# First cross attention: keys and values prepared three batches ahead, four stack slots

### What is the reference?

```python
def _L0_xattn_ref(latent_q, input_kv, W_Q, W_K, W_V, W_O, ...):
    lat = layer_norm(latent_q, ln_lat_g, ln_lat_b)
    inp = layer_norm(input_kv, ln_in_g, ln_in_b)
    Q = (lat @ W_Q).reshape(B, Lq, H, dqk)
    K = (inp @ W_K).reshape(B, Lkv, H, dqk)
    V = (inp @ W_V).reshape(B, Lkv, H, dv)
    scale = 1.0 / np.sqrt(dqk).astype(np.float32)
    attn = jnp.einsum('bqhd,bkhd->bhqk', Q, K) * scale
    attn = jax.nn.softmax(attn, axis=-1)
    out = jnp.einsum('bhqk,bkhd->bqhd', attn, V).reshape(B, Lq, V_CH)
    return out @ W_O

x = _layernorm(x + _L0_xattn_ref(x, ctx_768, ...), axis=-1)
```

### What does the change do?

The keys and values of a batch are prepared three iterations ahead (two before), with four slots of `kstack` and `vx` (three before). Statistics and normalisation of the context run four ahead (three before), those of the latents eight (seven before). The prologue also prepares batch 2. SyncE's order of context loads, key stacks and query stacks is written anew for the new lead.

```diff
--- before.py
+++ after.py
@@ -564,7 +564,9 @@
     (1, 0): [("val", 1), ("out", 0)], (1, 1): [("out", 1), ("zstats", 0)], (1, 2): [("val", 2), ("out", 2), ("normctx", 0)], (1, 3): [("norm", 0), ("znorm", 0)],
 }
 QSTEPS1 = {(0, 1, 3): [("turnx", 0)], (1, 0, 2): [("query", 0)], (1, 0, 3): [("query", 1)], (1, 1, 0): [("querymid", 0)]}
-ZLEAD = 7
+ZLEAD = 8
+KLEAD1 = 3
+KSLOTS1 = KLEAD1 + 1
 
 
 def beside1(b, hg, slot):
@@ -574,7 +576,7 @@
     if bb < B:
         found.append(("head", bb, 4 * hh + slot))
     for name, i in STEPS1[hg, slot]:
-        ahead = {"turn": 2, "key": 2, "keymid": 2, "val": 2, "stats": 3, "normctx": 3, "zstats": ZLEAD, "znorm": ZLEAD, "out": -1, "norm": -1}[name]
+        ahead = {"turn": KLEAD1, "key": KLEAD1, "keymid": KLEAD1, "val": KLEAD1, "stats": KLEAD1 + 1, "normctx": KLEAD1 + 1, "zstats": ZLEAD, "znorm": ZLEAD, "out": -1, "norm": -1}[name]
         if 0 <= b + ahead < B:
             found.append((name, b + ahead, i))
     if b // G + 1 < B // G:
@@ -610,8 +612,8 @@
         cx, cT = sb("cx", [128, 2, 3, DC]), sb("cT", [CK, 2, 2, S])
         kpieces, krest = sb("kpieces", [128, 2, C, 3, SP1], BF16), sb("krest", [128, C, S])
         qpieces, qrest = sb("qpieces", [128, C, 3, GT], BF16), sb("qrest", [128, C, GT])
-        kstack, qstack = sb("kstack", [96, 3, 2, 8, SP1], BF16), sb("qstack", [96, 2, 2, 8, GT], BF16)
-        vx = sb("vx", [128, 3, 3, D])
+        kstack, qstack = sb("kstack", [96, KSLOTS1, 2, 8, SP1], BF16), sb("qstack", [96, 2, 2, 8, GT], BF16)
+        vx = sb("vx", [128, KSLOTS1, 3, D])
         shift, dshift = sb("shift", [T, 2, 8]), sb("dshift", [T, 4, 4 * T], BF16)
         pT = sb("pT", [128, 3, 3, 4 * T])
         oT, rec, o, onT = sb("oT", [128, 4, T]), sb("rec", [T, 8]), sb("o", [T, D]), sb("onT", [128, C, T])
@@ -632,7 +634,7 @@
         done = {r: sem(f"{r}_done") for r in depth}
         cx_in = [sem("cx_in0"), sem("cx_in1")]
         w_in, const_in, consts_made, pads_made = sem("w_in"), sem("const_in"), sem("consts_made"), sem("pads_made")
-        stack_in = [sem(f"stack_in{i}") for i in range(3)]
+        stack_in = [sem(f"stack_in{i}") for i in range(KSLOTS1)]
         kp_out, qp_out = [sem("kp_out0"), sem("kp_out1")], sem("qp_out")
         qstack_in = [sem("qstack_in0"), sem("qstack_in1")]
         k_high, k_mid, k_low = sem("k_high"), sem("k_mid"), sem("k_low")
@@ -720,11 +722,11 @@
 
                 def head(b, h):
                     if h == 0:
-                        pe.wait_ge(stack_in[b % 3], 96 * (b // 3 + 1))
+                        pe.wait_ge(stack_in[b % KSLOTS1], 96 * (b // KSLOTS1 + 1))
                         if b % G == 0:
                             pe.wait_ge(qstack_in[b // G % 2], 96 * (b // G // 2 + 1))
                     p, signal = claim("pa", ("head", b, h))
-                    mm(p[0:T, 0:S], qstack[:, b // G % 2, 0, h, b % G * T:(b % G + 1) * T], kstack[:, b % 3, 0, h, 0:S],
+                    mm(p[0:T, 0:S], qstack[:, b // G % 2, 0, h, b % G * T:(b % G + 1) * T], kstack[:, b % KSLOTS1, 0, h, 0:S],
                        start=True, stop=True).then_inc(signal, 1)
 
                 def scores(b, hg, j):
@@ -737,7 +739,7 @@
                     for u in range(4):
                         h = 4 * hg + u
                         for i in range(2):
-                            last = mm(p[0:J, u * T:(u + 1) * T], kstack[:, b % 3, i, h, j0:j0 + J], qstack[:, b // G % 2, i, h, b % G * T:(b % G + 1) * T],
+                            last = mm(p[0:J, u * T:(u + 1) * T], kstack[:, b % KSLOTS1, i, h, j0:j0 + J], qstack[:, b // G % 2, i, h, b % G * T:(b % G + 1) * T],
                                       start=False, stop=True, skip_group_check=True)
                     last.then_inc(signal, 1)
 
@@ -751,7 +753,7 @@
                     p = banks["po"][0]
                     for u in range(4):
                         h = 4 * hg + u
-                        mm(p[32 * u:32 * u + 32, hg * T:(hg + 1) * T], vx[0:J, b % 3, j, 32 * h:32 * h + 32], pT[0:J, d % 3, j, u * T:(u + 1) * T],
+                        mm(p[32 * u:32 * u + 32, hg * T:(hg + 1) * T], vx[0:J, b % KSLOTS1, j, 32 * h:32 * h + 32], pT[0:J, d % 3, j, u * T:(u + 1) * T],
                            start=(j == 0), stop=(j == 2), skip_group_check=True)
                     for u in range(4):
                         last = mm(p[32 * u:32 * u + 32, (2 + hg) * T:(3 + hg) * T], ones32[0:J, :], pT[0:J, d % 3, j, u * T:(u + 1) * T],
@@ -808,6 +810,11 @@
                 key(1, 1)
                 for i in range(3):
                     val(1, i)
+                turn(2)
+                key(2, 0)
+                key(2, 1)
+                for i in range(3):
+                    val(2, i)
                 for h in range(8):
                     head(0, h)
                 for u in range(2 * B):
@@ -836,14 +843,14 @@
                     s = b % 2
                     sync.wait_ge(k_low, 2 * b + 2)
                     if b >= 2:
-                        sync.wait_ge(stack_in[(b - 2) % 3], 96 * ((b - 2) // 3 + 1))
+                        sync.wait_ge(stack_in[(b - 2) % KSLOTS1], 96 * ((b - 2) // KSLOTS1 + 1))
                     sync.dma_start(kp[s].rearrange("c s p n -> p c s n"), kpieces[:, s]).then_inc(kp_out[s], 16)
-                    if b >= 3:
-                        wait_full(sync, ("scores", b - 3, 1, 2))
+                    if b >= KSLOTS1:
+                        wait_full(sync, ("scores", b - KSLOTS1, 1, 2))
                     sync.wait_ge(kp_out[s], 16 * (b // 2 + 1))
                     for half, row, piece in KLOADS:
-                        dst_rows = kstack[:, b % 3, half].rearrange("p (c h) n -> p c (h n)", c=C)
-                        sync.dma_start(dst_rows[row:96:3], kp[s, :, piece].rearrange("c (d h) n -> d c (h n)", h=4)).then_inc(stack_in[b % 3], 16)
+                        dst_rows = kstack[:, b % KSLOTS1, half].rearrange("p (c h) n -> p c (h n)", c=C)
+                        sync.dma_start(dst_rows[row:96:3], kp[s, :, piece].rearrange("c (d h) n -> d c (h n)", h=4)).then_inc(stack_in[b % KSLOTS1], 16)
 
                 def store_queries(g):
                     sync.wait_ge(q_low, g + 1)
@@ -866,17 +873,19 @@
                 store_queries(0)
                 for part in range(2):
                     stack_queries(0, part)
-                stack_keys(1)
-                load_cx(3)
-                for b in range(2, B):
+                for b in range(1, KLEAD1):
+                    load_cx(b + 2)
                     stack_keys(b)
-                    if b + 2 < B:
-                        load_cx(b + 2)
-                    g, part = (b - 2) // G + 1, (b - 2) % G - 1
+                load_cx(KLEAD1 + 2)
+                for b in range(KLEAD1, B):
+                    stack_keys(b)
+                    g, part = (b - KLEAD1) // G + 1, (b - KLEAD1) % G - 1
                     if g < B // G and part in (0, 1):
                         if part == 0:
                             store_queries(g)
                         stack_queries(g, part)
+                    if b + 3 < B:
+                        load_cx(b + 3)
 
             @block.scalar
             def _(act):
@@ -899,7 +908,7 @@
                         elif name == "val":
                             what, J = ("val", b, i), JT[i][1]
                             wait_full(act, what)
-                            fn(vx[0:J, b % 3, i, :], bank_of(what)[0:J, 0:D], ACT.Copy).then_inc(done_of(what), 1)
+                            fn(vx[0:J, b % KSLOTS1, i, :], bank_of(what)[0:J, 0:D], ACT.Copy).then_inc(done_of(what), 1)
                         elif name == "turnx":
                             what = ("turnx", b, 0)
                             wait_full(act, what)
@@ -926,6 +935,7 @@
                 do([("turn", 0, 0), ("key", 0, 0), ("key", 0, 1), ("keymid", 0, 0), ("keymid", 0, 1)])
                 do([("turnx", 0, 0), ("query", 0, 0), ("query", 0, 1), ("querymid", 0, 0), ("val", 0, 0), ("val", 0, 1), ("val", 0, 2)])
                 do([("turn", 1, 0), ("key", 1, 0), ("key", 1, 1), ("keymid", 1, 0), ("keymid", 1, 1), ("val", 1, 0), ("val", 1, 1), ("val", 1, 2)])
+                do([("turn", 2, 0), ("key", 2, 0), ("key", 2, 1), ("keymid", 2, 0), ("keymid", 2, 1), ("val", 2, 0), ("val", 2, 1), ("val", 2, 2)])
                 for u in range(2 * B):
                     b, hg = divmod(u, 2)
                     if u >= 3:
@@ -982,6 +992,7 @@
                 pool.wait_ge(const_in, 32)
                 do([("stats", 0, 0), ("zstats", 0, 0), ("zstats", 1, 0), ("zstats", 2, 0), ("zstats", 3, 0), ("keymid", 0, 0), ("keymid", 0, 1)])
                 do([("stats", 1, 0), ("querymid", 0, 0), ("stats", 2, 0), ("zstats", 4, 0), ("zstats", 5, 0), ("zstats", 6, 0), ("keymid", 1, 0), ("keymid", 1, 1)])
+                do([("stats", 3, 0), ("zstats", 7, 0), ("keymid", 2, 0), ("keymid", 2, 1)])
                 for hg in range(2):
                     diagonal(0, hg)
```

(1 more changed line is left out.)

### Where does the old version spend its time?

The page is one execution under the profiler, slowest core; times in us unless marked ns, Lnnn a source line. Parts: engine busy times, 40 slices in busy tenths (PEclk is TensorE's granted clock), DMA queues, the critical chain, the costliest instruction groups (busy, mean ns, idle before and its releaser), DMA issues. The chain is left out here.

```text
span 1682.2 us, 30994 instructions
## 1 busy us (share of the span) xinstructions
PE 1414.4 (84%) x12234; PEld 1046.3 (62%) x12234; DVE 857.2 (51%) x1884; ACT 694.7 (41%) x1324; POOL 485.4 (29%) x625
## 2 busy tenths in 40 slices
PE   5889885579878786873998939999999599999998
PEld 3656653356555554442665625666666499999998
DVE  2476684454445343561455535656566354444446
ACT  5665622233223232541333214555555354444442
POOL 3343442232223221232555423332332111111112
PEclk8587566697689888776899868999999799999999
DMA  5431103342333321004333054444432310001001
GB/s 161 109 91 52 45 2 113 110 137 72 100 109 88 110 87 61 3 1 127 89 89 89 1 142 129 138 126 123 133 112 84 102 38 26 26 26 39 26 1 40
DMA packets 88898, 132.85 MB, mean 79 GB/s; under 512 B 10315, under 2 KB 71118, under 8 KB 88242
## 3 DMA queue, kind: packets, MB, share of 16 engines
q1 hardware_dynamic: 83826, 126.12, 25.1%
q10 hardware_dynamic: 4928, 4.74, 0.9%
HBM read 94.82 MB, written 35.82 MB: 78 GB/s over the span
## 5 line engine op out<-in xcount | busy, mean ns | idle before, releaser
L2610 DVE TENSOR_TENSOR m_hid_lo<-m_hid,m_hid_hi 128x400 fp32r<-128x400 f32 x144 | 95.4, 662 | 172.5 <-ACT m_hid_hi L2496 167.4
L2211 DVE TENSOR_REDUCE c_shift<-c_pa 100x1 f32<-100x361 f32 x256 | 133.6, 530 | 73.7 <-PE c_pa L1936 71.1
L2142 ACT ACTIVATE c_pT<-c_pb,c_colbias 128x400 f32<-128x400 f32 (+1 forms) x192 | 114.0, 594 | 94.0 <-PE c_pb L1948 93.5
L2492 ACT ACTIVATE m_hid<-m_up 128x400 f32<-128x400 f32 x144 | 72.7, 506 | 167.0 <-PE m_up L2430 164.0
L2442 PE MATMUL m_down<-m_w_hi,m_hid_hi 128*128 128x256 f32 (+1 forms) x468 | 130.9, 280 | 0.7 <-DVE m_hid_lo L2610 0.7
L2442 PE MATMUL m_down<-m_w_hi,m_hid_lo 128*128 128x256 f32 (+1 forms) x468 | 130.8, 279 | 0.0
L2442 PE MATMUL m_down<-m_w_lo,m_hid_hi 128*128 128x256 f32 (+1 forms) x468 | 130.6, 279 | 0.0
L1009 DVE TENSOR_REDUCE c_shift<-c_pa 100x1 f32<-100x361 f32 x128 | 67.0, 528 | 101.1 <-PE c_pa L727 101.0
L2508 POOL TENSOR_TENSOR m_w_lo<-m_raw,m_w_hi 128x1024 fp32r<-128x1024 f32 x18 | 43.3, 2405 | 260.5 <-ACT m_w_hi L2479 260.5
L727 PE MATMUL c_pa<-c_kstack,c_qstack 96*100 96x361 bf16 x128 | 49.4, 392 | 66.1 <-DMA c_kstack<-c_kp 40.1
L1936 PE MATMUL c_pa<-c_kstack,c_qstack 97*100 97x361 bf16 x256 | 85.4, 339 | 12.1 <-DMA c_qstack<-c_qp 12.1
(11 more groups left out here) (294 smaller groups left out, 3636.6 us busy)
## 6 DMA issues: line engine op xcount, KB each, us to landing
c_kstack<-c_kp SPq DMA_DIRECT2D x192, 181.0 KB, 3.2
c_kp<-c_kpieces SPq DMA_DIRECT2D x32, 543.0 KB, 4.1
s_qstack<-s_qp SPq DMA_DIRECT2D x48, 200.0 KB, 3.8
s_kstack<-s_kp SPq DMA_DIRECT2D x48, 200.0 KB, 3.7
c_qstack<-c_qp SPq DMA_DIRECT2D x48, 200.0 KB, 3.5
m_raw<-in_experts SPq DMA_DIRECT2D x18, 512.0 KB, 3.6
s_qp<-s_qpieces SPq DMA_DIRECT2D x8, 600.0 KB, 3.5
s_kp<-s_kpieces SPq DMA_DIRECT2D x8, 600.0 KB, 5.1
```

The costliest lines, as they stand in the source:

```text
L2142: fn(pT[0:J, u % 3, j, :], bank_of(what)[0:J, 0:GT], ACT.Exp, bias=colbias[0:J, j, b:b + 1], scale=0.25).then_inc(done["pb"], 1)
L2211: v.tensor_reduce(shift[:, b % 2, h:h + 1], bank_of(("head", b, h))[0:T, 0:S], AX, ALU.max).then_inc(done["pa"], 1)
L2492: fn(hid[:, u % 3, :], up_banks[u % 4][:, 0:GT], ACT.Silu).then_inc(hid_made, 1)
L2610: v.tensor_tensor(hid_lo[:, e % 2, f, g * GT:(g + 1) * GT], hid[:, n % 3, :], hid_hi[:, e % 2, f, g * GT:(g + 1) * GT].bitcast(F32), ALU.s ...
```

### What were the times without the change?

| what | us |
|---|---|
| time, median of 3 runs | 1693.76 (1681.2 to 1695.42) |
| profiled execution, its own time | 1684.03 |
| its span | 1682.2 |
| TensorE matmul busy | 1414.4 (84%) |
| VectorE busy | 857.2 (51%) |
| ScalarE busy | 694.7 (41%) |
| GpSimd busy | 485.4 (29%) |
| first and last start of the head matmul L727 | 297.9 and 648.9 |

### What did the forecast say?

TensorE was taken to set the pace in the first cross attention, losing time to load waits and a slow clock. Waits of 39 us plus some 20 of clock, less 10, gave about 49 us gained: 1642 us, range 1612 to 1670.

### What happened to the run time?

New time over old: 0.9606, so faster.

| what | before | after |
|---|---|---|
| time, median of 4 runs | 1690.8 (1681.2 to 1695.42) | 1621.24 (1614.74 to 1625.86) |
| profiled execution, its own time | 1684.03 | 1625.86 |
| its span | 1682.2 | 1624.1 |
| TensorE matmul busy | 1414.4 | 1397.1 |

The ratio to the kernel before is 0.9606 (95% interval 0.9571 to 0.9640), which is 66.6 us of 1690.8 (60.9 to 72.5).

What follows compares the result with a forecast made beforehand.

Steps and rivals of the forecast that it cites:

- The waits for the key stack go, 33 us for eleven of them: First cross attention, TensorE's first score matmul: eleven of 12 c_kstack waits go, about 33 us; the first is mostly refilled.
- The three waits put down to "issue", one in every fourth batch, stay: First score matmul of every fourth batch: second half of the query stack stays queued behind key loads; 22 us remain.
- Latents normalised eight batches ahead, 6 us: Turns of the latents on TensorE: ZLEAD 8 makes c_z one batch earlier, which gains 6 us.
- The clock gives back 20 us: TensorE in the first cross attention: the granted clock gives back some 20 us on top of 39 us of waits.
- an end near 600 us: First cross attention: sixteen iterations, three query groups, the kept waits and slow clock end near 600 us instead of 660.
- 8 us of slow clock behind each of the three kept waits: TensorE after each kept "issue" wait: 8 us of slow clock, counted in the stage's estimated end and left in place.
- Ten us off for meeting VectorE and ScalarE more often: First cross attention: a faster TensorE meets VectorE and ScalarE more often, so 10 us are taken off the gain.
- No other wait goes: TensorE in the first cross attention: only the key stack and c_z waits are counted as going, 39 us.
- The strongest way to the other side: Longer prologue costs 10 us, a context or query load wait adds 4 us in most batches: 1705 us; slower 0.03.

### Why was the prediction right in direction and mechanism, and short in size?

The main cause of the gain is that the key stack of each batch now lands before TensorE needs it. TensorE had waited 40.1 us for it in 12 waits and had then run slowly; after the change it waits for no key load. With only that wait taken out of the kernel before (all batches reading the keys of batch 0), the kernel took 1632.97 us, a ratio of 0.9677, against 1621.24 us and 0.9606 for the whole change. With the change in place but the store and loads of twelve batches held back, those twelve batches waited again and the time was 1666.83 us, ratio 0.9878. There 31% of the gain stayed: in part for the batches that were not held, and whether the earlier preparation gives something by itself is open. Four slots without the earlier preparation gave a ratio of 1.0012: the slots allow the lead, and are worth nothing alone.

The steps, one by one:

- **The waits for the key stack go, 33 us for eleven of them.** Right: none of the 40.1 us is left. The first of the twelve (7.4 us) was said to be refilled by the longer prologue. It was: batch 2's work and a new wait of 6.8 us for VectorE's half of the turned context moved the first score matmul from 302.6 to 316.4 us, though the next head, which had waited until 311.2 us, starts at 316.9 us.
- **The three waits put down to "issue", one in every fourth batch, stay.** Right: 21.7 us became 19.6 us. The reading that they are the second half of the query stack, queued behind the key loads, was right as well: loading both halves at once removed them and took the changed kernel from 1621.24 to 1590.48 us.
- **Latents normalised eight batches ahead, 6 us.** The three waits for c_z went (6.7 us). With the latents back at seven they returned (6.2 us), but the time was 1621.89 us against 1621.24 us. So that term was real as a wait and is not seen in the time.
- **The clock gives back 20 us.** This term is half of the miss. Its mechanism was right, its size too small: the same 3168 matmuls took 26.3 us less, 290.6 in place of 316.9 us, at a mean granted clock of 0.89 in place of 0.81. Filling the old waits with matmuls of constants brought them to 274.4 us, so at least 42.5 us of slow clock had been there to win. The 20 us were no reading of the clock but what was left of an end near 600 us, which rests on estimates; one of them, 8 us of slow clock behind each of the three kept waits, was too high: with these waits gone the matmuls took 17.5 us less, under 6 us for each. The size also varies: in the kernel with the latents at seven 31.4 us less idle time came with 37.4 us less of matmul time. And not every wait cost clock: in the kernel before, an iteration with a wait of 2.3 us ran at 1.00, while the 20 us behind one of 7.8 us ran at 0.59.
- **Ten us off for meeting VectorE and ScalarE more often.** About right in size: inside the loop the new waits are 3.6 us for c_cx, 2.7 for c_xT and 2.3 put down to "issue" at the key matmuls, 8.6 us in all, and 1.4 us for c_cx in the prologue. None of them is put down to ScalarE. With the key waits alone taken away, and the preparation left two batches ahead, such waits came too (4.2 us for c_cx, 2.3 at the key matmuls), so they do come with the faster loop.
- **No other wait goes.** The sum had nothing for it, and it is the other half of the miss. It counted 39 us of waits that go; 51.9 us went (40.1, 6.7, 3.0 for the first query stack, 2.1 of the group waits) and 16.8 came (the 10.0 above and the 6.8 in the prologue). The net is 35.1 us, not 39 - 10 = 29: the first query stack and the group waits, at nothing in the sum, are 5.1 of the 6.1 us between the two.

Put together, the sum said 29 of waits and 20 of clock, 49 us; in the stage the two traces show 35.5 and 26.3, 61.8 us, and 58.1 us over the whole span. The stage is 12.8 us beyond the sum, 6.5 of it from the waits and 6.3 from the clock. That the measured ratio gives 66.6 us is in part the choice of executions: the profiled one of the kernel before was 6.8 us faster than its median (1684.03 against 1690.8 us), that of the changed kernel the slowest of its four, 4.6 us above its median.

The 1642 us do not follow exactly from the 49 either: taken off the 1693.76 us that was known, they give 1645 us, and off the profiled 1684.03 us, 1635 us.

The strongest way to the other side, a longer prologue with a new load wait in most batches at a low clock, did not come: the first score matmul was 14 us later, but the first head of the next batch, on which the loop goes on, only 5.7 us, and TensorE waits in no batch for a context load or a key load. The time of 1621.24 us lies within the stated range, 21 us below the 1642 us that were forecast, and the measured gain of 66.6 us (60.9 to 72.5) is above the 49 us.

### What carries over to other kernels?

Price a wait of TensorE at more than its length where the clock falls behind it: here 35.5 us of idle time removed brought 26.3 us more from the clock. Look first whether it does fall, as behind a wait of 2.3 us it stayed at 1.00. Where a load comes through a chain of a conversion, a store and loads back, count from the end of the chain and give it an iteration of lead; a further slot alone does nothing if the issuer never waited for one. The Trainium skill says the like in DMA: Bandwidth & Descriptors, section "Rules for kernel authors" (issue the DMA early, compute, wait late), and this case's times, 1690.8 and 1621.24 us, agree. A wait that the profile puts down to "issue" and that comes once per group is worth a look at the issuing queue: issuing three loads of each group an iteration earlier was worth another 31 us.

### What did the runs show of the hardware that was not expected?

- 288 matmuls of constants, 69.2 us of extra work on the limiting engine, made the kernel faster by a ratio of 0.9821, with the granted clock of the stage at 0.94 in place of 0.81.
- With the three query waits gone from the changed kernel too, the clock was 0.96 over the whole stage and the 3162 recorded matmuls took 273.2 us, about the 274.4 us of the kernel with filled waits. Two ways of ending the idle time reach the same matmul time.
- Of two kernels with almost the same order, the one that waited 6.2 us more for c_z ran its stage at 0.93, the other at 0.89, in one profiled execution each. The sum of the waits alone did not fix the clock; the four executions of the changed kernel had 0.865 to 0.880 over their whole span, and what decides between them was not tried.
